# Moving the output transposes of step 4 one place later, and dropping the unread products ahead of them

## The chip, the cores and the metric
The kernel runs as one program on the 8 cores of one Trainium2 chip, two images of the batch of 16 on each core. The cores exchange nothing. The time is the device time of the slowest core, in microseconds (us).

## What is computed
The input is x of 16 x 128 x 32 x 32. Three blocks follow one another: a convolutional attention, a sparse attention stack of four layers, and a mixture of eight experts of which each token uses two. The change lies in the attention stack. One of its layers, on each image of 1024 tokens with 8 heads of 32 channels, is

```
h  = layernorm(x);  q, k, v = h@Wq, h@Wk, h@Wv;  g = sigmoid(h@Wg)
kc, vc = means of k and v over blocks of 4 tokens
pc = softmax(q.kc over the blocks before the token);      oc = pc @ vc
f  = softmax over the own block and the best other block;  of = f @ v
w  = softmax over the last two tokens;                     ow = w @ v
x  = x + (g0*oc + g1*of + g2*ow) @ Wo
```

After the second and the fourth layer comes x = x + leaky(layernorm(x)@W1 + b1)@W2 + b2. The product with `Wo` is the one that the change touches: its left side, the summed output of the three attentions, has tokens in its rows and must be transposed before it can be multiplied.

## The kernel before, in words
The attention stage is cut into 16 segments: 4 layers x 2 images x 2 halves of the blocks (`G` = 2). A segment holds 4 token tiles (`R` = 4), each in two units of four heads, so 8 units, and the stage has 128 units (`UNITS`). One step `s` of the main loop belongs to unit `s`. Segments of an even number score their queries against one chunk of 128 blocks, segments of an odd number against two, so their steps are longer.

Within step `s` TensorE (PE, lines 1379 to 1425) does, in this order: the jobs of place 0; at even steps the transposes of the block outputs of the tile before (`pvt`, L1388); the transposes of the exponentials (`e`, L1397), with the score products of the next unit between and behind them (L1326) and their mask (L1333); the jobs of place 1; the product with the block values (`pv`, L1412); the jobs of place 2; the gather of selected keys and values of the unit before (`gather`, L1360 and L1365); the running sum that keeps one candidate (`hot`, L1423 and L1424); the jobs of place 3. ScalarE (ACT, lines 1153 to 1204) reads the results out of PSUM in the same order: place 0, `pvt`, `e`, place 1, then the exponentials of the next unit (L1136), `pv`, place 2, the exponentials of the selection, the gathered values `v_sel` (L1197), `hot`, place 3. Copies out of PSUM that pass through the helper are all recorded on L1073. VectorE (DVE) does `candidates` (L1786), `largest` (L1777, which yields the bias of the exponentials), `add_terms` (L1849, which writes `o_tok`), in some steps the own block's scores and the residual sum (L1900), then `selected_products` (L1794) and the rest. GpSimd (POOL) does the weights and the terms.

What a segment does beside its units stands in two tables of (step, place): `HEAD` (L799) for the projections of the segment to come and `TAIL` (L798) for the output of the segment before. `TAIL`'s first entry places the job `ot`, the transposes of `o_tok` (L1281, eight of 128x128, evacuated by ACT in two copies into `oT`), its second the job `wo`, the product with `Wo` (L1286, 16 products), which waits for both copies. From the tables one list, `X_ORDER` (L830 to L838), is built; it sets the order of every job on PE and on ACT and gives each job in turn one of four PSUM banks, so a job waits until the fourth job before it has been read out (`free`, L1234).

`ot` waits until `o_tok` has its last tile. Ahead of that wait stands `keep_warm` (L1306 to L1309): 6 or 10 bf16 products of 128x512 (`WARM`, by the segment's parity) into the bank that the transposes then overwrite; nobody reads them. The tail of an even segment runs in an odd one and has 6 of them, the tail of an odd segment runs in an even one and has 10. The tail of the last segment, number 15, has no segment to follow and runs in the closing stage, at the places `(UNITS, 4 + n)`, which do not come from `TAIL`'s numbers.

Of the kernel before, what the change touches and what calls it, by code (L numbers as in the profile page):

```python
# [64 lines left out]
def tile_columns(t):  # L65

    g, r = divmod(t, R)
    return slice(r * NBLK + g * P, r * NBLK + (g + 1) * P)


def build(nc, x, constants, tri, iota8, nsa_w, ffn_w, conv_wq, conv_wp, conv_wkv, conv_bn,
          moe_w1, moe_w2, moe_rw, moe_b1, moe_b2, x1_store, out):
    ctx = ExitStack()
    with ctx:
# [687 lines left out]
        def unit(u):  # L762

            tile, a = divmod(u, CH)
            seg, r = divmod(tile, R)
            return seg, seg % G, r, a, R * (seg % G) + r

        def layer_of(seg):
            return seg // (IMAGES * G)

        def weights_of(seg):
            return w[:, layer_of(seg) % 2]
# [4 lines left out]
        def ffn_of(seg):  # L777
            return layer_of(seg) // (LAYERS // FFNS)
# [3 lines left out]
        def fht_side(seg):  # L782

            return (seg + 1) % G if seg + 1 < SEGS else seg % G

        def columns(g):

            return hT[:].rearrange("c (r n) -> c r n", r=R)[:, :, g * P:(g + 1) * P]
# [4 lines left out]
        def at(place, *jobs):  # L793
            JOBS.setdefault(place, []).extend(jobs)

        TAIL = ((4, 0), (4, 2), (6, 1), (6, 3), (7, 1), (7, 3))  # L798
        HEAD = (((-4, 3), "ht"), ((-3, 1), "qt 0"), ((-3, 2), "qt 1"), ((-2, 2), "kc"), ((-2, 2), "qk 0"),  # L799
                ((-2, 3), "qk 3"), ((-1, 1), "vg 3"), ((-1, 2), "vc"), ((-1, 2), "qk 1"), ((-1, 3), "vg 0"), ((0, 1), "qk 2"),  # L800
                ((0, 2), "vg 1"), ((0, 3), "vg 2"))
# [1 line left out]
        def jobs_at(u, place):  # L803
            return JOBS.get((u, place), [])


        for k in range(SEGS):
            nxt = PER * (k + 1)
            last = k == SEGS - 1
            places = [(UNITS, LAST_TAIL + n) for n in range(len(TAIL))] if last else [(nxt + n, place) for n, place in TAIL]  # L810
            at(places[0], ("ot", k, 0), ("ot", k, 1))
# [24 lines left out]
        STEADY = len(X_ORDER)  # L836
        for n in range(len(TAIL)):
            X_ORDER = X_ORDER + jobs_at(UNITS, LAST_TAIL + n)  # L838
# [18 lines left out]
        def evacuated(eng, key):  # L857

            if key[0] in DVE_KEYS:
                eng.wait_ge(xa_ready, UPDATES.index(key) + 1)  # L860
            else:
                eng.wait_ge(act_out, ACT_USE[key] + 1)
# [52 lines left out]
        for k in range(SEGS):  # L915
            g = k % G
            slot = 0
            for r in OWN_ORDER:
                t, n = R * g + max(r, 0), max(r, 0) + 1
# [86 lines left out]
            eng.wait_ge(vdot_pool, units)  # L1006

        PARTS = 2
        WARM = (6, 10)

        WHOLE_UNITS = (2 * CH, CH)

# [16 lines left out]
        def layers():  # L1029
            with nc.Block() as block:  # L1030
# [202 lines left out]
                def _(pe):  # L1233
                    def free(key):  # L1234

                        after = X_AFTER[X_USE[key]]
                        if after is not None:
                            read_out(pe, X_ORDER[after])
                        return x_bank(key)

                    def project(key):
                        name, seg, n = key
                        g, cur = seg % G, weights_of(seg)
                        bank = free(key)
                        if name in ("ht", "fht"):
                            if name == "fht":
                                pe.wait_ge(normed, R * (FFN_NORMS.index(seg) + 1))
                            elif seg >= G:
                                pe.wait_ge(head_normed, R * (HEAD_NORMS.index(seg) + 1))
                            rows = hn[:, R * g:R * (g + 1)] if name == "fht" or seg < G else hn_head  # L1250
                            for r in range(R):
                                last = nc.tensor.transpose(bank[:, r * P:(r + 1) * P], rows[:, r, :], ident)
                        elif name == "qt":
                            evacuated(pe, ("ht", seg, 0))
                            if seg % GROUPS == 0 and layer_of(seg) >= 2:
                                pe.wait_ge(w_loaded, 16 * (layer_of(seg) - 1))
                            last = nc.tensor.matmul(bank, cur[:, WQ + n * P:WQ + (n + 1) * P], columns(g), start=True, stop=True)
                        elif name == "kc":
                            pe.wait_ge(hm_ready, seg + 1)
                            for a in range(CH):  # L1260
                                last = nc.tensor.matmul(bank[:, a * P:(a + 1) * P], cur[:, WK + a * P:WK + (a + 1) * P],
                                                        h_mean[:, g * P:(g + 1) * P], start=True, stop=True)
                        elif name == "vc":
                            last = nc.tensor.matmul(bank[:, 0:HD], h_mean[:, g * P:(g + 1) * P], cur[:, WV:WV + HD],
                                                    start=True, stop=True)
                        elif name == "qk":
                            t = R * g + n
                            evacuated(pe, ("qt", seg, 1))
                            for a in range(CH):
                                nc.tensor.transpose(bank[:, a * P:(a + 1) * P], qT[:, a, t * P:(t + 1) * P], ident)  # L1270
                            last = nc.tensor.matmul(bank[:, HD:2 * HD], hT[:, tile_columns(t)], cur[:, WK:WK + HD], start=True, stop=True)
                        elif name == "vg":

                            last = nc.tensor.matmul(bank[:, 0:HD + 3 * H], hT[:, tile_columns(R * g + n)], cur[:, WV:WV + HD + 3 * H],
                                                    start=True, stop=True)
                        elif name == "ot":
                            if n == 0:
                                keep_warm(bank, WARM[g])
                            pe.wait_ge(o_ready, R * (seg + 1))
                            for r in range(R):  # L1280
                                last = nc.tensor.transpose(bank[:, r * P:(r + 1) * P], o_tok[:, r, n * P:(n + 1) * P], ident)  # L1281
                        elif name == "wo":
                            evacuated(pe, ("ot", seg, CH - 1))
                            for r in range(R):
                                for a in range(CH):
                                    last = nc.tensor.matmul(bank[:, r * C:(r + 1) * C], oT[:, a, r * P:(r + 1) * P],  # L1286
                                                            cur[:, WO + a * C:WO + (a + 1) * C], start=(a == 0), stop=(a == CH - 1))
                        elif name == "ff1":
                            evacuated(pe, ("fht", seg, 0))
                            last = nc.tensor.matmul(bank, f_all[:, ffn_of(seg), F1 + n * P:F1 + (n + 1) * P], columns(fht_side(seg)),  # L1290
                                                    start=True, stop=True)
                        elif name == "ff2":

                            pe.wait_ge(leaky_ready, CH * (FFN_SEGS.index(seg) + 1))
                            for r in range(R):
                                for a in range(CH):
                                    last = nc.tensor.matmul(bank[:, r * C:(r + 1) * C], z_buf[:, a, r * P:(r + 1) * P],
                                                            f_all[:, ffn_of(seg), F2 + a * C:F2 + (a + 1) * C],
                                                            start=(a == 0), stop=(a == CH - 1))
                        last.then_inc(x_full, 1)  # L1300

                    def project_all(u, place):
                        for key in jobs_at(u, place):
                            project(key)

                    def keep_warm(bank, count):  # L1306

                        for n in range(count):
                            nc.tensor.matmul(bank, identb[:], maskb[:], start=True, stop=True)  # L1309
# [68 lines left out]
                    for s in range(UNITS + 1):  # L1378
                        seg, g, r, a, t = unit(s)
# [46 lines left out]
                    for step, *of in FINISH:  # L1426
                        m = of[0] if of else 0
                        g = m % G
# [713 lines left out]
```

## Time and profile before

| | |
|---|---|
| device time, median of 3 runs | 1137.21 us (1135.55 to 1144.97) |
| profiled execution, span of the slowest core (core 5) | 1134.2 us |
| spans of the 8 cores | 1125.8 to 1134.2 us |
| unread products (L1309) | 128, 377 to 634 ns each by the profile |
| output transposes (L1281) | 128, median 273 ns by the profile |

Of the profiled execution the span is what is known of its time; the median of the runs stands 3.0 us above it. A single PE row shows a length with the pipeline's fill and drain in it, and rows overlap: what a group costs PE is the distance between its start and the start of the next. In a timeline row the two numbers are start and length in us from the start of the span, `xN` the number of instructions merged, and the bracket the idle time of the engine before the row and what ended it. The granted clock of PE (column PEclk) is a share of 2.4 GHz: 1.00 is 2.4 GHz, 0.50 is 1.2 GHz.

### The profile page before, as it was taken

How to read it: one execution, taken by the hardware profiler on the slowest of the kernel's cores; microseconds unless marked ns; L12 is line 12 of the kernel's file. 1: busy time of each engine (PE TensorE's matmuls, PEld its weight loads, DVE VectorE, ACT ScalarE, POOL GpSimd, SP SyncE). 2: the span in 40 equal slices, each digit the busy share in tenths (PEclk: the TensorE clock that was granted, in tenths of full speed). 3: DMA queues.
4: the chain of work that ended last, by engine and by line, in shares of the span. 5: the costliest groups of instructions: out<-in, count | busy, mean ns of one | idle time of the engine just before them, and what ended most of it. 6: DMA issues, size and time to landing. Idle time of an engine off the chain costs nothing.

```text
span 1134.2 us, 22780 instructions; the slowest of 8 cores (1125.8 to 1134.2 us)
## 1 busy us (share of the span) xinstructions
PE 1052.4 (93%) x7524; PEld 729.8 (64%) x7524; DVE 872.6 (77%) x1801; ACT 756.6 (67%) x2365; POOL 681.0 (60%) x1072
## 2 busy tenths in 40 slices
PE   4988999999999999889998999999999998998898
PEld 2755566766676677567766676667666765665676
DVE  4363778797878887878877887888788876788786
ACT  2345687868786868667776777787768775864343
POOL 2112557586758684958676767685768677576310
PEclk9989999999999999999998999999999998998999
DMA  4000000000000000000000000000000000001000
GB/s 128 1 19 28 1 10 2 11 1 11 1 10 1 30 1 11 1 11 1 7 5 6 25 2 11 5 7 2 10 6 6 2 10 1 30 1 56 1 19 20
DMA packets 8034, 14.53 MB, mean 13 GB/s; under 512 B 1208, under 2 KB 3968, under 8 KB 7792
## 3 DMA queue, kind: packets, MB, share of 16 engines
q1 hardware_dynamic: 7920, 13.08, 3.6%
q8 instruction: 63, 1.03, 0.4%
q14 instruction: 51, 0.42, 0.1%
HBM read 6.80 MB, written 2.10 MB: 8 GB/s over the span
## 4 chain that ended last, share of the span: by engine, by line
PE 39%; DVE 30%; ACT 15%; POOL 9%; issue 7%; DMA 1%; SPq 0%; DVEq 0%; POOLq 0%; ACTq 0%
ACT e_tok L1136 7%; PE ps L1365 6%; DVE neg_max L1777 5%; PE ps L1326 4%; PE ps L1397 4%; DVE hot L1786 3%; DVE prod L1794 3%; DVE lg L1800 3%; DVE o_tok L1849 2%; POOL own_prod L1517 2%; DVE kv_part L1026 2%; ACT v_sel L1197 2%; PE ps L1412 2%; PE ps L1490 2%; DVE lg L1856 2%
## 5 line engine op out<-in xcount | busy, mean ns | idle before, releaser
L1136 ACT ACTIVATE e_tok<-ps,neg_max 128x128 f32<-128x128 f32 (+1 forms) x384 | 156.5, 423 | 102.8 <-DVE neg_max L1777 102.8
L1365 PE MATMUL ps<-kv_part,hot 128*128 128x256 f32 x1152 | 188.4, 306 | 0.0
L1365 PEld LDWEIGHTS ps<-kv_part,hot 128*128 128x128 f32 x1152 | 155.2, 190 | 18.2 <-issue 10.4
L1326 PE MATMUL ps<-k_mean,big_a 32*128 32x256 f32 (+1 forms) x1024 | 153.8, 376 | 4.0 <-ACT e_tok L1136 3.4
L1794 DVE TENSOR_TENSOR prod<-ps,qs 128x512 f32<-128x512 f32 x128 | 87.7, 685 | 81.9 <-ACT v_sel L1197 81.4
L999 POOL TENSOR_TENSOR terms<-v_sel,pt 128x512 f32<-128x512 f32 x126 | 146.9, 1226 | 4.9
L1849 DVE TENSOR_REDUCE o_tok<-terms 128x256 f32<-128x1792 f32 (+1 forms) x64 | 141.2, 2207 | 1.1 <-POOL terms L1553 1.1
L1786 DVE TENSOR_SCALAR hot<-e_blk,e_top 128x512 bf16<-128x512 f32 x192 | 100.9, 534 | 36.9 <-ACT e_blk L1073 34.4
L1073 ACT ACTIVATE e_blk<-ps 128x512 f32<-128x512 f32 x192 | 116.5, 633 | 18.2 <-PE ps L1397 17.1
L1397 PE MATMUL ps<-const,e_tok 128*128 128x128 f32 x768 | 123.9, 284 | 0.9 <-ACT hot L1073 0.3
L1326 PEld LDWEIGHTS ps<-k_mean,big_a 32*128 32x128 f32 x1024 | 77.2, 184 | 53.4 <-issue 41.0
L1073 ACT ACTIVATE hot<-ps 128x512 fp32r<-128x512 f32 x192 | 111.2, 626 | 0.0
L1517 POOL TENSOR_TENSOR own_prod<-qs,kv 128x256 f32<-128x256 f32 (+1 forms) x64 | 105.7, 1662 | 5.8 <-ACT kv L1073 5.8
L1397 PEld LDWEIGHTS ps<-const,e_tok 128*128 128x128 f32 x768 | 84.1, 141 | 37.3 <-ACT hot L1073 13.9
L1360 PE MATMUL ps<-kv,hot 128*128 128x256 f32 x384 | 102.9, 391 | 0.0
L1197 ACT ACTIVATE v_sel<-ps 128x512 f32<-128x512 f32 x128 | 79.3, 620 | 21.5 <-PE ps L1365 13.2
L1777 DVE TENSOR_REDUCE neg_max<-ps 128x4 f32<-128x512 f32 (+1 forms) x96 | 90.9, 947 | 0.8 <-PE ps L1333 0.7
L1800 DVE TENSOR_REDUCE lg<-prod 128x16 f32<-128x512 f32 x128 | 87.8, 686 | 4.4
L1562 POOL TENSOR_TENSOR terms<-kv,pt 128x256 f32<-128x256 f32 (+1 forms) x64 | 89.6, 1401 | 0.1
L1625 POOL TENSOR_TENSOR sums<-sums,gates 128x24 f32<-128x24 f32 x64 | 15.0, 235 | 112.7 <-DVE sums L1826 111.7
L1136 ACT ACTIVATE e_tok<-ps,neg_last 128x256 f32<-128x256 f32 (+1 forms) x128 | 52.1, 421 | 41.8 <-DVE neg_last L1777 41.8
L1136 ACT ACTIVATION_READ_ACCUMULATOR e_tok<-ps,neg_max 128x1 f32 x384 | 79.6, 207 | 0.0
(241 smaller groups left out, 2306.2 us busy)
## 6 DMA issues: line engine op xcount, KB each, us to landing
kv_prev<-kv SPq DMA_DIRECT2D x16, 254.0 KB
w<-nsa_w SPq DMA_DIRECT2D x1, 1050.0 KB
w<-nsa_w SPq DMA_DIRECT2D x2, 525.0 KB, 3.7
kv<-x SPq DMA_DIRECT2D x2, 512.0 KB, 7.0
x_store<-v_sel SPq DMA_DIRECT2D x2, 512.0 KB, 2.6
qs<-x_store SPq DMA_DIRECT2D x2, 512.0 KB, 3.2
own_prod<-moe_w SPq DMA_DIRECT2D x2, 512.0 KB, 4.8
out<-kv SPq DMA_DIRECT2D x4, 256.0 KB, 2.0
```

The source lines that it names most:

```text
L999: return engine.tensor_tensor(terms[:, u // CH % 2, a * P:(a + 1) * P, 0:R].rearrange("p (h d) j -> p h j d", h=HC), v_sel[:, u % VSLOTS, ...
L1073: ins = nc.scalar.activation(dst, src, func, **kw)
L1136: nc.scalar.activation(e_tok[:, s % 2, h, 0:n], score(s, h), ACT.Exp, bias=max_of(s)[:, h:h + 1], accum_out=sums[:, t, 0, a * HC + h:a * H ...
L1326: last = nc.tensor.matmul(score(u, h), qT[rows, a, t * P:(t + 1) * P], k_mean[rows, seg // G % 2, a, 0:n], start=pair == 0, stop=False)
L1365: last = nc.tensor.matmul(dst, one, kv_part[:, c, part, a * HC + h, :], start=(c == 0 and part == 0), stop=(c == g and part == PARTS - 1))
L1397: last = nc.tensor.transpose(dst[:, h * P:(h + 1) * P], e_tok[:, s % 2, h, c * P:(c + 1) * P], ident)
L1517: nc.gpsimd.tensor_tensor(own_prod[:, slot:slot + n].rearrange("p j (h d) -> p j h d", h=H), q, keys, ALU.mult).then_inc(own_mul, 1)
L1777: nc.vector.tensor_reduce(max_of(u).rearrange("p (k b) -> p k b", k=PAIRS), scores(u), AX.X, ALU.max, negate=True).then_inc(negmax_ready, 1)
L1786: nc.vector.tensor_scalar(hot0[:, c, :], chunks(e_blk, u)[:, c, :], e_top[:, 0:1], None, ALU.is_ge).then_inc(hot0_ready, 1)
L1794: nc.vector.tensor_tensor(prod[:, u % 2], gathers[:, :, :, 0, :], q.unsqueeze(2).broadcast_to([P, HC, R, DH]), ALU.mult).then_inc(kdot_rea ...
L1800: nc.vector.tensor_reduce(lg[:, t, a * HC:(a + 1) * HC, R:2 * R], prod[:, u % 2], AX.X, ALU.add).then_inc(sel_ready, 1)
L1849: nc.vector.tensor_reduce(o_tok[:, r, :], terms[:, tile % 2, :, 0:terms_count(tile)], AX.X, ALU.add).then_inc(o_ready, 1)
```

## The change
`TAIL`'s first entry goes from place 0 to place 1 of the same step 4. With it `X_ORDER` changes, and so the order on PE and on ACT and the banks of step 4: `ot` comes behind `pvt`, behind the transposes of the exponentials and behind the next scores with their mask, and ahead of `pv`; its two copies on ACT come behind those of `pvt` and `e` and ahead of the next unit's exponentials. The 6 or 10 unread products ahead of `ot` are gone everywhere. The tail of segment 15 keeps its place and loses its 10 products.

```diff
-        TAIL = ((4, 0), (4, 2), (6, 1), (6, 3), (7, 1), (7, 3))
+        TAIL = ((4, 1), (4, 2), (6, 1), (6, 3), (7, 1), (7, 3))
...
         PARTS = 2
-        WARM = (6, 10)
...
                         elif name == "ot":
-                            if n == 0:
-                                keep_warm(bank, WARM[g])
                             pe.wait_ge(o_ready, R * (seg + 1))
                             for r in range(R):
                                 last = nc.tensor.transpose(bank[:, r * P:(r + 1) * P], o_tok[:, r, n * P:(n + 1) * P], ident)
```

## Rows read from the trace of the kernel before

**Rows 1.** The page: span, then busy time, share and instructions of each engine.

```profile
span 1134.2 us, 22780 instructions; the slowest of 8 cores (1125.8 to 1134.2 us)
PE 1052.4 (93%) x7524; PEld 729.8 (64%) x7524; DVE 872.6 (77%) x1801; ACT 756.6 (67%) x2365; POOL 681.0 (60%) x1072
```

**Rows 2.** Timeline of PE, tail of segment 0 (step 4 of segment 1).

```profile
178.21 1.46 PE L1309 MATMUL ps<-maskb,identb 128*128 128x512 bf16 x6
179.56 1.09 PE L1281 MATMUL ps<-const,o_tok 128*128 128x128 f32 x8
180.49 0.42 PE L1388 MATMUL ps<-const,pv_t 128*128 128x128 f32 x2
180.96 0.66 PE L1397 MATMUL ps<-const,e_tok 128*128 128x128 f32 x4
...
183.72 0.64 PE L1412 MATMUL ps<-e_blk,vc 128*32 128x128 f32 x16
184.29 2.05 PE L1286 MATMUL ps<-w,hn 128*128 128x128 f32 x16
```

**Rows 3.** Timeline of ACT, same stretch.

```profile
178.89 0.29 ACT L1073 ACTIVATE pv_t<-ps 128x128 f32<-128x128 f32 x1
...
180.75 1.13 ACT L1073 ACTIVATE hn<-ps 128x512 f32<-128x512 f32 x2
...
185.23 0.48 ACT L1136 ACTIVATE e_tok<-ps,neg_max 128x256 f32<-128x256 f32 x1 [1.76 <-DVE neg_max L1777]
```

**Rows 4.** Chain that ended last (start, length, what): its first piece off PE after 180.96.

```profile
219.76 0.61 ACT e_blk L1073
```

**Rows 5.** Timeline of PE, tail of segment 1 (step 4 of segment 2).

```profile
232.82 0.38 PE L1424 MATMUL ps<-hot,trib 128*128 128x512 bf16 x1 [0.41 <-DVE hot L1786]
233.04 2.32 PE L1309 MATMUL ps<-maskb,identb 128*128 128x512 bf16 x10
235.78 1.09 PE L1281 MATMUL ps<-const,o_tok 128*128 128x128 f32 x8 [0.43 <-DVE o_tok L1849]
...
237.03 0.49 PE L1326 MATMUL ps<-k_mean,big_a 32*128 32x128 f32 x4
...
239.15 2.05 PE L1286 MATMUL ps<-w,hn 128*128 128x128 f32 x16
```

**Rows 6.** Timeline of ACT, same stretch.

```profile
234.69 0.29 ACT L1073 ACTIVATE pv_t<-ps 128x128 f32<-128x128 f32 x1
...
242.96 0.60 ACT L1197 ACTIVATE v_sel<-ps 128x512 f32<-128x512 f32 x1 [1.20 <-PE ps L1360]
```

**Rows 7.** Chain that ended last, step 4 of segment 2.

```profile
236.84 1.78 POOL own_prod L1517
...
243.83 0.59 DVE prod L1794
```

**Rows 8.** Timeline of PE: two idle stretches close together; then a single one elsewhere.

```profile
477.49 0.41 PE L1388 MATMUL ps<-const,pv_t 128*128 128x128 f32 x2 [1.15 <-ACT pv_t L1073]
...
480.50 1.08 PE L1252 MATMUL ps<-const,hn 128*128 128x128 f32 x4 [0.85 <-POOL hn L1533]
...
1015.88 0.41 PE L1388 MATMUL ps<-const,pv_t 128*128 128x128 f32 x2 [1.70 <-ACT pv_t L1073]
```

**Rows 9.** Windows: length, busy us of PE, PEld, DVE, ACT, POOL; PEclk, DMA share, GB/s.

```profile
480.20:483.70 3.50, 3.20 (x19) 2.52 (x20) 0.90 (x2) 0.78 (x1) 3.42 (x3) 0.52 0.00 0
...
1016.50:1020.00 3.50, 3.50 (x38) 2.14 (x36) 1.90 (x5) 2.71 (x6) 3.08 (x4) 1.00 0.00 0
...
1040.10:1043.50 3.40, 3.40 (x13) 2.67 (x12) 1.07 (x3) 1.31 (x2) 2.41 (x9) 0.50 0.00 0
1043.50:1047.00 3.50, 3.50 (x11) 1.87 (x10) 3.08 (x3) 0.00 (x0) 3.39 (x2) 0.51 0.00 0
```

**Rows 10.** Timeline of PE, tail of segment 15 in the closing stage.

```profile
1046.29 2.66 PE L1309 MATMUL ps<-maskb,identb 128*128 128x512 bf16 x10
1049.54 1.09 PE L1281 MATMUL ps<-const,o_tok 128*128 128x128 f32 x8 [0.59 <-DVE o_tok L1849]
```

## The prediction, made before the changed kernel was run

> **What bounds the kernel now.** I read the page first. PE is marked busy for 93% of the span [rows 1], but that is a sum over stretches with different limits and says little about one job, so the chain of waits comes next, a segment at a time. In an odd segment, from the transposes of the exponentials in step 4 on, the chain holds PE and nothing else, from 180.96 us [rows 2] to 219.76 us [rows 4]: 38.8 us in which PE waits for nobody. What PE gains or loses at the head of this stretch reaches the next segment whole. In an even segment the same step is bounded elsewhere: the chain runs through GpSimd's product of queries and keys and then along VectorE to 243.83 us [rows 7], and PE is not on it. One edit, then, has two prices. The segments repeat this pattern: 8 tails of even segments (0, 2, ... 14) run in odd ones, 7 tails of odd segments (1, 3, ... 13) run in even ones, and the tail of segment 15 stands alone in the closing stage.
>
> **The change in an odd segment (8 tails).** Before: the unread products start at 178.21, the output transposes at 179.56, those of `pv_t` at 180.49, those of the exponentials at 180.96, `pv` at 183.72 and `wo` at 184.29 [rows 2]. The eight output transposes cost PE 180.49 - 179.56 = 0.93 us, or 0.116 us each.
>
> After: PE comes free of the running sum at about 178.4, where the unread products really began to stand in its way. The first thing in its queue is `pvt`, which waits for ACT's copy `pv_t`, done at 178.89 + 0.29 = 179.18 [rows 3]. Its two transposes take 0.23, so the exponentials start at 179.41, which is 1.55 us earlier. From there to `pv` is 183.72 - 180.96 = 2.76, so the output transposes start at 182.17 and end at 183.10. `o_tok` was ready at about 179.5, so they wait for nothing. `pv` takes 0.57, and PE reaches `wo` at 183.67. But `wo` waits for two copies on ACT. The first can start when four transposes are done, at 182.17 + 0.47 + 0.1 = 182.74; the two take 1.13 [rows 3], so `wo` starts at about 183.9, not at 184.29. Gain: 0.4 us a tail. Its bounds: if ACT comes late by that much again, nothing; if the copies were free, 184.29 - 183.67 = 0.62. Eight tails give -3.2 us, with ends at 0 and -5.0.
>
> The Trainium skill (TensorE: Matmul & The Clock Gate, Back-to-back issue gap) gives about 81 ns a product for a sustained stream of this width. The row gives 116 ns for these f32 transposes; by the page's figure the eight would cost 0.65 us and the eight tails would gain about 2 us more, but the measured row decides.
>
> ACT: the two copies (1.13 us) now stand ahead of the next unit's exponentials and of the copy of `pv`. ACT is free of its two `hot` copies at 180.9 (there the first `hn` copy of the output begins, 180.75 by the profile's overlap) [rows 3]; `pvt` and two `e` copies of some 0.55 us end near 182.4, the two new ones at 183.87. The exponentials wait for VectorE until 185.23 and ACT was idle for 1.76 us ahead of them [rows 3]: the copies are hidden by that wait. Without that cover each tail would pay 1.13 us. VectorE is not sped up by the earlier `e`: its reciprocals, which wait for GpSimd, stand ahead of `candidates` in its queue. POOL and SP are passed by nothing, and the change issues no DMA. The banks change, but each new fourth predecessor is read out before its bank is asked for. The next writer of `o_tok` waits for the output transposes, two steps' worth of VectorE work later; moving them by 3 us does not reach it.
>
> **The change in an even segment (7 tails).** Here `pvt` starts at 234.69 + 0.29 = 234.98 [rows 6] and the first score products, at 237.03 before [rows 5], at 235.21. From there to `wo` is 239.15 - 237.03 = 2.12, plus 0.93 for the moved transposes: 238.26. The copies end later: the transposes start some 0.3 (eight `pv` products, half of the 0.57 above) ahead of 237.33, at about 237.0, so the second copy ends at 237.0 + 0.57 + 1.13 = 238.7, and `wo` starts then, 0.45 earlier. That is worth nothing: VectorE takes up the gathered values at 243.83 [rows 7] whatever they do, and ACT has them at 242.96 + 0.60 = 243.56 [rows 6], a slack of 0.27 that grows to 0.7. Sum: 0.
>
> What goes is PE's cover. Before, PE was idle 0.41 and 0.43 us with ten products between [rows 5]; after, it is idle 0.41 and then from about 233.2 to 234.98, 1.8 us, so 2.2 us within 2.6. The trace has two neighbours. Idle stretches of 1.15 and 0.85 us close together [rows 8] are followed by a granted clock of 0.52, which is the lower level, for 3.5 us [rows 9]. A single one of 1.70 [rows 8] is followed by 1.00 [rows 9]. The new pattern lies between them, nearer to the first. I take a fall in half of the seven tails.
>
> The Trainium skill (TensorE: Matmul & The Clock Gate, Why this matters for your kernels) advises against idle gaps between bursts of products, since the throttle then returns. That speaks against this change, and the rows just named bear it out in one of two cases.
>
> The price of a fall: in 3.5 us at the lower level PE does half its work (the four transposes of [rows 8] at 480.50 take 1.08 where a set of four took 0.66 [rows 2]), a loss of 1.75 us, less the slack of 0.7: 1.05. Its ends: 0, if the fall meets idle time; and 2.7, if it lasts the 6.9 us that two windows in the closing stage show [rows 9], 3.4 less 0.7. Taken: 3.5 tails at 1.0 = +3.5 us.
>
> **The last tail.** It keeps its place. Its ten products fill PE from 1046.29, and `ot` waits for VectorE until 1049.54 [rows 10]. Without them nothing is waited for less, but PE is idle for 3.2 us, longer than anything above, and I take it that the clock falls. The output's transposes and `wo` are on the chain here. At the lower level `wo`, 2.05 long [rows 5], costs 2 us more, and half of the eight transposes some 0.5 to 0.7: 0 to +2.7. I take +1.7, one stretch's loss.
>
> **Sum.** -3.2 + 0 + 3.5 + 1.7 = +2.0 us on the profiled execution's 1134.2 [rows 1]; the median shown, 1137.21, stands 3.0 above that span, and the difference is carried over to it: 1139.2 us. A measurement of this kernel can tell about 1%, 11.4 us, from no change; my forecast is no change.
>
> **The rivals.**
> *The clock holds everywhere.* Then only the gain is left: 1137.2 - 3.2 = 1134.0. For it: the single idle stretch of 1.70 us that nothing followed. Against it: the pair that was followed, and the longer idle time at the end. 0.35.
> *The clock falls in every even segment and stays down for 6.9 us.* The place is steps 4 and 5 of segments 2, 4, ... 14; the price is 2.7 each, 18.9 for seven, with 2.7 at the end and -3.2: +18.4, 1155.6 us, slower. It decides beyond 1% once (11.4 + 3.2 - 1.7) / 2.7 = 4.8, so five of seven tails, pay in full. For it: PE's idle time is there in each of the seven. Against it: the fall after the pair of [rows 8] lasted 3.5 us, not 6.9, and PE has more work in the steps that follow than there. 0.08.
> *The earlier start is worth all of its 1.55 us in each odd segment*, because the moved transposes and the copies vanish in waits that I don't see: -12.4, 1124.8. Against it: PE has no wait in those 38.8 us [rows 4], so the 0.93 must show. 0.03.
> *Nothing is gained in odd segments, either*: `wo` behind its two copies eats the 0.4. That replaces one wait by another and gives 1137.2, or 1142.4 with the falls of the forecast. It includes the case that the move is void as it is for the last tail. 0.07.
>
> **The numbers.** The forecast has 0.47. Its own spread: -5.0 to 0 for the odd tails, 0 to 7 falls at 1.05 in the even ones, 0 to 2.7 at the end. The range is 1130 to 1147: down to the held clock with the larger gain and the scatter of runs, up to all seven falls at the usual length with little gain. Faster by over 1% needs the third rival or an unseen gain beside the first: 0.05. Slower by over 1% is the second rival and a little of the forecast's tail: 0.09. Within 1%: 0.86.
>
> **What would show it.** In the timeline of the odd tails: exponentials' transposes about 1.0 us after the running sum, where it was 2.6; output transposes right behind the mask without a wait; `wo` about 0.4 us earlier against the step's start. In the even tails: an idle stretch of about 1.8 us ahead of `pv_t`'s transposes, the step's length unchanged where the clock stays at 1.00 and about 1 us longer where it reads 0.5. In the closing stage: 0.5 over `wo`. It would be wrong if ACT's idle time ahead of the exponentials in the odd tails is gone, if VectorE in the even ones starts its candidates earlier than before, or if the stretch after an odd tail no longer has PE alone on the chain.

## The result: 1.4% slower, and the profile after

The changed kernel takes 1152.17 us (1151.1 to 1153.87, four runs), the kernel before 1136.38 us in the same comparison. The ratio is 1.0136, with a 95% interval of 1.0081 to 1.0191. That lies above the range of the prediction, whose forecast was no change at 1139.2. It lies close to the second rival (the clock falls in every even segment), which was given 1155.6 us and a chance of 0.08. In some executions one die is slower and shows a lower mean clock; the ratios leave these out, and single stages are compared beside the times.

The page of the changed kernel, beside [rows 1]: the span, the busy times, the clock row of the 40 slices (each digit the granted clock in tenths).

```profile
span 1151.4 us, 22540 instructions; the slowest of 8 cores (1142.5 to 1151.4 us)
PE 1047.9 (91%) x7396; PEld 735.0 (64%) x7396; DVE 875.4 (76%) x1801; ACT 758.1 (66%) x2365; POOL 681.0 (59%) x1072
PEclk9888999979998999999988999899989998998899
```

The clock row of the kernel before:

```profile
PEclk9989999999999999999998999999999998998999
```

128 products are gone, and PE's busy time has fallen by 4.5 us where 128 products at some 0.22 us each (1.35 for the six of [rows 2]) should have taken 28 us with them. Some of what is left has become slower. The other engines are busy as before, so the 17 us between the spans are waiting and slower products. In the clock row the dents below 9 now come again and again.

**Where the time went.** The table is worked out from all eight cores of a profiled run. The attention stage is counted from the end of VectorE's maximum of unit 0 to that of unit 127, the closing stage from there to the end of ScalarE's last copy. A fall is a stretch at a granted clock of 0.50, the lower of the two levels. "In step 4" counts the seven even tails on eight cores, 56 places in all. "At the handover" counts the last step of an even segment and the first of the next odd one, for the five of these without a feed-forward tail nearby, 40 places.

| | attention stage, median (us) | segments 2 / 4 / 10 / 12 | closing stage, median | falls in step 4 | at the handover |
|---|---|---|---|---|---|
| before | 924.9 | 51.8 / 51.8 / 51.8 / 51.8 | 110.2 | 0 of 56 | 2 of 40 |
| after | 937.1 | 54.5 / 54.1 / 52.6 / 53.6 | 112.7 | 55 of 56 | 20 of 40 |

The attention stage accounts for +12.2 us and the closing stage for +2.5. That is 14.7 of the 15.8 us between the medians. In the attention stage a core now spends 67 us at the lower clock on average, where it spent 24. At the three handovers that the table leaves out (segments 6, 8 and 14) falls went the other way, from 22 of 24 places in their last two steps to 11.

**An even tail.** The timeline of PE on core 7 in step 4 of segment 2, which answers to [rows 5]:

```profile
226.51 0.38 PE L1421 MATMUL ps<-hot,trib 128*128 128x512 bf16 x1 [0.42 <-DVE hot L1783]
228.80 0.66 PE L1385 MATMUL ps<-const,pv_t 128*128 128x128 f32 x2 [1.92 <-ACT pv_t L1072]
...
230.12 1.11 PE L1394 MATMUL ps<-const,e_tok 128*128 128x128 f32 x4
...
232.30 1.91 PE L1278 MATMUL ps<-const,o_tok 128*128 128x128 f32 x8
234.14 0.66 PE L1409 MATMUL ps<-e_blk,vc 128*32 128x128 f32 x8
234.99 2.25 PE L1283 MATMUL ps<-w,hn 128*128 128x128 f32 x16 [0.19 <-ACT hn L1072]
```

The same core in windows (length, busy us of PE, PEld, DVE, ACT, POOL, then the clock):

```profile
226.90:228.70 1.80, 0.00 (x0) 0.00 (x0) 1.80 (x2) 1.71 (x11) 1.80 (x5) 0.99 0.00 0
228.70:232.10 3.40, 3.30 (x16) 2.16 (x17) 2.21 (x5) 2.06 (x6) 3.40 (x4) 0.50 0.00 0
232.10:235.50 3.40, 3.21 (x20) 2.45 (x19) 2.97 (x5) 1.85 (x7) 2.82 (x7) 0.50 0.00 0
235.50:239.00 3.50, 3.50 (x25) 3.15 (x24) 1.92 (x9) 0.91 (x6) 3.35 (x5) 1.00 0.02 5
```

The idle stretch is 1.92 us and follows one of 0.42. PE executes nothing in it, and at its end the clock goes to 0.50 and stays there for 6.8 us. The transposes of the exponentials have a length of 1.11 instead of 0.66, the eight output transposes 1.91 instead of 1.09. VectorE, on the same core, shows what that does to the chain of [rows 7]:

```profile
237.28 0.69 DVE L1897 TENSOR_TENSOR xa<-ps,xa 128x512 f32<-128x512 f32 x1 [1.55 <-PE ps L1283]
...
239.64 0.69 DVE L1791 TENSOR_TENSOR prod<-ps,qs 128x512 f32<-128x512 f32 x1 [0.48 <-ACT v_sel L1196]
```

The same two instructions before, on core 5:

```profile
241.97 0.68 DVE L1900 TENSOR_TENSOR xa<-ps,xa 128x512 f32<-128x512 f32 x1
...
243.75 0.66 DVE L1794 TENSOR_TENSOR prod<-ps,qs 128x512 f32<-128x512 f32 x1
```

Before, VectorE ran through this stretch without a wait. Now it waits 1.55 us for `wo` and 0.48 us for the gathered values, which makes 2.03. PE was off the chain here with some slack, and a clock of one half used the slack up.

**An odd tail.** The timeline of PE on core 4 in step 4 of segment 1, which answers to [rows 2]:

```profile
178.82 0.41 PE L1385 MATMUL ps<-const,pv_t 128*128 128x128 f32 x2 [0.94 <-ACT pv_t L1072]
...
181.73 1.04 PE L1278 MATMUL ps<-const,o_tok 128*128 128x128 f32 x8
182.69 0.64 PE L1409 MATMUL ps<-e_blk,vc 128*32 128x128 f32 x16
183.59 2.02 PE L1283 MATMUL ps<-w,hn 128*128 128x128 f32 x16 [0.26 <-ACT hn L1072]
```

And of ACT, which answers to [rows 3]:

```profile
182.37 1.08 ACT L1072 ACTIVATE hn<-ps 128x512 f32<-128x512 f32 x2 [0.71 <-PE ps L1278]
184.44 0.47 ACT L1135 ACTIVATE e_tok<-ps,neg_max 128x256 f32<-128x256 f32 x1 [0.99 <-DVE neg_max L1774]
```

The order is the predicted one. The output transposes wait for nothing, `wo` waits 0.26 us for its copies, and ACT's copies end ahead of the exponentials, which still wait 0.99 us for VectorE. The clock doesn't fall after 0.94 us of idle time, and segments 1 and 11, which have no fall of their own, take 59.8 us for 60.0 before.

**The last tail**, on core 4:

```profile
1059.82 1.78 PE L1278 MATMUL ps<-const,o_tok 128*128 128x128 f32 x8 [2.83 <-DVE o_tok L1846]
1062.39 3.75 PE L1283 MATMUL ps<-w,hn 128*128 128x128 f32 x16 [0.78 <-ACT hn L1072]
```

After 2.83 us without work PE takes 3.75 us for the 16 products with `Wo` instead of 2.05, and the wait before the transposes is the same one as in [rows 10], for `o_tok`.

### The profile page after: what moved, and what is told of

It is laid out like the page before. It is cut to its first block, busy times and chain, and to the rows that moved or that the text cites. A ratio compares the mean times of both kernels' runs of the same rounds, so it can differ in the third digit from the quotient of the medians.

```text
span 1151.4 us, 22540 instructions; the slowest of 8 cores (1142.5 to 1151.4 us)
## 1 busy us (share of the span) xinstructions
PE 1047.9 (91%) x7396; PEld 735.0 (64%) x7396; DVE 875.4 (76%) x1801; ACT 758.1 (66%) x2365; POOL 681.0 (59%) x1072
## 4 chain that ended last, share of the span: by engine, by line
PE 46%; DVE 25%; ACT 14%; issue 7%; POOL 6%; DMA 1%; SPq 0%; DVEq 0%; ACTq 0%; POOLq 0%
ACT e_tok L1135 7%; PE ps L1362 6%; PE ps L1323 6%; DVE neg_max L1774 5%; PE ps L1394 5%; DVE hot L1783 3%; PE ps L1283 3%; DVE prod L1791 3%; DVE lg L1797 3%; PE ps L1487 2%; PE ps L1273 2%; PE ps L1270 2%; PE ps L1330 2%; ACT v_sel L1196 2%; PE ps L1409 1%
## 5 line engine op out<-in xcount | busy, mean ns | idle before, releaser
L1323 PE MATMUL ps<-k_mean,big_a 32*128 32x256 f32 (+1 forms) x1024 | 160.3, 390 | 4.0 <-ACT e_tok L1135 3.4
L1394 PE MATMUL ps<-const,e_tok 128*128 128x128 f32 x768 | 127.6, 291 | 0.6 <-ACT hot L1072 0.3
L1323 PEld LDWEIGHTS ps<-k_mean,big_a 32*128 32x128 f32 x1024 | 80.5, 192 | 55.6 <-issue 42.1
L1394 PEld LDWEIGHTS ps<-const,e_tok 128*128 128x128 f32 x768 | 87.2, 145 | 35.8 <-ACT hot L1072 14.0
L1421 PE MATMUL ps<-hot,trib 128*128 128x512 bf16 x192 | 73.8, 384 | 7.4 <-DVE hot L1783 7.3
```

The costliest lines, as they stand in the source:

```text
L1323: last = nc.tensor.matmul(score(u, h), qT[rows, a, t * P:(t + 1) * P], k_mean[rows, seg // G % 2, a, 0:n], start=pair == 0, stop=False)
L1394: last = nc.tensor.transpose(dst[:, h * P:(h + 1) * P], e_tok[:, s % 2, h, c * P:(c + 1) * P], ident)
```

## The experiments

Theory A: PE's idle time ahead of `pv_t`'s transposes (and ahead of the last tail) lets the granted clock fall, and the lower clock is the whole loss. Theory B: the new order costs by itself, by the two copies on ACT or by the banks. The experiments put unread products back in different places, into the bank that the next transposes overwrite anyway.

**All three places covered.** `cover_all`, and the same kernel again as `cover_all_again`; `COVER` is (8, 4), so 8 products in even and 4 in odd segments. The main lines of the edit:

```diff
                             dst = free(("pvt", s // CH - 1, 0))
+                            if s % PER == 4 and s > PER:
+                                keep_warm(dst, COVER[g])
                             evacuated(pe, ("pv", s - 1, 0))
...
                         elif name == "ot":
+                            if n == 0 and seg == SEGS - 1:
+                                keep_warm(bank, 10)
```

> The changed order, with unread bf16 products of 128x512 put back into the idle time that the change opened: 8 in even and 4 in odd segments at the head of step 4, into the bank of pv_t's transposes and ahead of their wait, and 10 ahead of the last tail's wait. Theory A (PE's idle time lets the granted clock fall, and the lower clock is the whole loss): no fall in step 4 of an even segment, even segments back at 51.8 us, odd ones at 59.8, closing stage back at 110.2 us after the last maximum, time of before less 8 x 0.2 = about 1135 us. Theory B (the new order itself costs, by ACT's two copies ahead of the exponentials or by the banks): even segments stay at 53 to 55 us and the time at about 1150.

> The same kernel as the first with all three covers, since three of its timed runs were disturbed. Theory A: 0 to 1.6 us under the kernel before; theory B: over 1150 us.

Measured: of the first, two of four runs count, 1141.05 and 1142.41 us beside 1140.14 for the kernel before. The second has a ratio of 1.0011 (0.9992 to 1.0030). Falls in step 4: 0 of 56 in each. Attention stage: 924.4 and 926.9 us. In the second, closing stage 110.2 or 110.3 on five cores. The order is that of the changed kernel, so theory B is out with both of its causes, and for the falls in step 4 theory A stands. The expected gain of 1.6 us didn't show in the time, though segments 1 and 3 take 59.7 us. The handovers tell why: 14 and 17 falls of 40 places, where the kernel before has 2, at about 1.8 us each on the chain. These falls come with the new order, as is shown further down.

**Even segments alone covered.** `COVER = (8, 0)`, nothing at the end.

> The changed order with 8 unread products ahead of pv_t's transposes in the even segments alone; none in odd ones, none at the end. Theory A: the seven falls in even segments are gone and the one over the last tail stays, so even segments at 51.8 us, odd at 59.8, closing stage at 112.7: before - 1.6 + 2.5 = about 1137.3 us. If the odd segments' 0.9 us of idle time mattered too, falls show there and the time is over 1140. Theory B: about 1150.

Measured: ratio 1.0028 (1.0002 to 1.0055), which is +3.2 us where +0.9 was expected; falls in step 4: 0 of 56; attention stage 924.8, closing stage 112.8. The timeline of core 0 in step 4 of segment 2:

```profile
231.72 0.38 PE L1424 MATMUL ps<-hot,trib 128*128 128x512 bf16 x1 [0.44 <-DVE hot L1786]
231.94 1.89 PE L1307 MATMUL ps<-maskb,identb 128*128 128x512 bf16 x8
233.93 0.44 PE L1388 MATMUL ps<-const,pv_t 128*128 128x128 f32 x2
...
237.82 2.02 PE L1284 MATMUL ps<-w,hn 128*128 128x128 f32 x16 [0.47 <-ACT hn L1073]
```

The window behind the products:

```profile
233.40:236.80 3.40, 3.30 (x26) 2.24 (x24) 2.73 (x5) 2.79 (x10) 3.40 (x5) 1.00 0.00 0
```

Eight products end as `pv_t` arrives, and the clock reads 1.00. `wo` even waits 0.47 us for its copies, and the segment still takes 51.8: that wait is off the chain. The odd segments, uncovered, take 59.8 us with no fall in step 4, so their 0.94 us of idle time costs 0.1 us at most (59.7 with the four products). What is left of the loss is the 2.5 us of the closing stage.

**Half the cover.** `COVER = (4, 0)`.

> 4 unread products instead of 8 ahead of pv_t's transposes in even segments: 0.9 of the 1.9 us idle time covered, some 1.0 left plus the 0.4 ahead. If the fall needs the whole stretch, the even segments are back at 51.8 us; if it goes by the share left idle, some of the seven tails fall and cost 0.8 to 2.1 us each. One look: count the falls on the eight cores.

Measured, in one run: falls in step 4: 0 of 56. The timeline of core 0, then the window behind it:

```profile
226.61 1.02 PE L1307 MATMUL ps<-maskb,identb 128*128 128x512 bf16 x4
228.61 0.44 PE L1388 MATMUL ps<-const,pv_t 128*128 128x128 f32 x2 [0.97 <-ACT pv_t L1073]
```

```profile
228.40:231.80 3.40, 3.19 (x32) 2.40 (x32) 2.40 (x5) 2.79 (x9) 3.40 (x4) 1.00 0.00 0
```

An idle stretch of 0.97 us after one of 0.44 leaves the clock alone, one of 1.92 after 0.42 did so in one place of 56. Four products of 0.86 us together are as good as eight in step 4. At the handovers this kernel has falls in 20 of 40 places.

**The last tail alone covered.** The 10 products at the end, none elsewhere.

> The changed kernel with the 10 unread products kept ahead of the last tail alone. Theory A: the attention segments as in the changed kernel (even ones 52.6 to 55 us, seven falls), and the closing stage back from 112.7 to 110.2 us: 2.5 us of the loss, about 1149.5.

Measured, in one run: 1152.33 us; falls in step 4: 56 of 56; attention stage 938.4; closing stage 110.3. The stages came out as expected. The time is 3 us over the expectation, a miss. In part that is the closing stage: the slowest core is number 7, where (as on core 6) the clock fell over the last tail in spite of the ten products, and the closing stage is still 112.7; on the six others it is 110.2 or 110.3. Ten products are 2.2 us of a wait whose length depends on the clock before it, and that made the closing stage worth the last two experiments.

**The order of before without the products.** `WARM = (0, 0)`.

> The order of before, without the unread products. Theory A: PE is idle 2.5 us ahead of the output transposes of even segments and over 3 at the end, the clock falls in all seven even tails, and the output transposes, pv_t's and the exponentials' all run behind it at the lower level: as slow as the changed kernel or slower, 1152 to 1160 us. Theory B: the products cost and give nothing, so 1136 us as before.

Measured: ratio 1.0221 (1.0160 to 1.0282) against the changed kernel's 1.0136 (1.0081 to 1.0191). The two intervals overlap, so the stage decides: 949.6 us of attention against 937.1. Falls in step 4: 45 of 56, and 29 of them last 10.2 us, a length that the changed kernel doesn't have there. At the handovers: 1 of 40. The timeline of PE on core 0, then of VectorE:

```profile
230.30 1.94 PE L1281 MATMUL ps<-const,o_tok 128*128 128x128 f32 x8 [2.68 <-DVE o_tok L1849]
...
236.22 3.52 PE L1286 MATMUL ps<-w,hn 128*128 128x128 f32 x16
```

```profile
235.18 1.00 DVE L1786 TENSOR_SCALAR hot<-e_blk,e_top 128x512 bf16<-128x512 f32 x1 [1.61 <-ACT e_blk L1073]
```

This puts the changed order in its place. With no products at all it is the better of the two: the exponentials no longer stand behind the output transposes, so VectorE's `candidates` (L1786) aren't late, as they are here by 1.61 us. An even segment without products takes 55.9 us in the old order and 54.5 in the new. Odd segments take 60.0 us with the six products and without, so there the products cost nothing and their removal gave nothing; the 0.2 us of the changed kernel come from the order.

**The products moved with the transposes.** `TAIL` as changed, `WARM` as before, so that the products stand behind the mask.

> The new order with the 6 or 10 unread products kept directly ahead of the output transposes, so behind the mask. Theory A: the idle 1.9 us ahead of pv_t's transposes stays uncovered and the products come some 1.8 us later; falls stay in most even segments, and in odd ones the 6 products now lie on PE's unbroken stretch: 8 x (1.3 - 0.2) = +9 us, and 0 to 10 more for falls: 1145 to 1155 us. Theory B: as the changed kernel plus the products, over 1155.

Measured: ratio 1.0342 (1.0300 to 1.0385), 39 us slower where 9 to 19 was expected. The timeline of core 0 in step 4 of segment 2, then the window of the products:

```profile
230.00 0.41 PE L1388 MATMUL ps<-const,pv_t 128*128 128x128 f32 x2 [1.92 <-ACT pv_t L1073]
...
232.00 4.01 PE L1309 MATMUL ps<-maskb,identb 128*128 128x512 bf16 x10
```

```profile
232.10:235.50 3.40, 3.40 (x10) 1.21 (x8) 1.82 (x5) 0.00 (x0) 2.90 (x6) 0.50 0.00 0
```

Products that come after the idle time mostly don't prevent the fall (45 of 56 places); they run under it, take 4.01 us instead of 2.32 and fill no wait, so all of it delays the output transposes, `pv` and `wo`. Odd segments take 61.1 us, 1.3 more than the 59.8 without products, which is the price expected of the six. The even ones, at 55.7 us, are what was underestimated: on the two cores where segment 4 or 12 has no fall at all it still takes 53.6 for 51.8, so 1.8 us are the ten products' own.

**The closing stage.** `cover_close`: all three places, with 14 products at the last tail, and 16 more ahead of the experts' first product. `cover_close26`: `COVER = (8, 0)`, the same 16, and 26 at the last tail.

```diff
                             if k == 0:
+                                keep_warm(ps[:, 0, :], 16)
                                 pe.wait_ge(experts_loaded, 32)
```

> The cover of all three places (8, 4, and now 14 unread products ahead of the last tail), and 16 more in the closing stage ahead of the first product of the experts, where PE was idle 3.7 us in every trace so far. If PE's idle time there is what lets the clock fall over the closing stage's head, the stage reads 1.00 from there on and takes 108 to 109.5 us after the last maximum in place of 110.2; the time is 1 to 2 us under that of the kernel before. If the fall there hits work that waits anyhow, it stays at 110.2 and the time at that of before less 1.

> As the kernel with 16 products in the closing stage, but with 26 in place of 14 ahead of the last tail and none in odd segments. In the last run the clock stayed at 1.00 ahead of the last tail, so 14 products were done in 3.2 us of a wait of 6.2, PE was idle for 3.1 and the fall came over the output transposes and the product with Wo: 114.1 us in place of 110.2. Theory A: 26 products (5.6 us) fill that wait, no fall there, and the closing stage takes 110.2 us or less; the time equals that of before or is up to 2 us under it. If the stage stays at 112 to 114 us, what is lost there isn't the clock over the last tail.

Measured: the first is slower than before, 1.0051 (1.0034 to 1.0067), with 114.1 us in the closing stage; the second is level, 1.0009 (0.9985 to 1.0033), with 110.3 on three cores, 111.8 on three, and more on cores 0 and 1, whose clock was 0.81 for most of the stage. Core 0 of the first (the trace has 13 of the 14 products):

```profile
1037.19 3.18 PE L1309 MATMUL ps<-maskb,identb 128*128 128x512 bf16 x13
1043.44 1.25 PE L1281 MATMUL ps<-const,o_tok 128*128 128x128 f32 x8 [3.07 <-DVE o_tok L1852]
1045.48 3.76 PE L1286 MATMUL ps<-w,hn 128*128 128x128 f32 x16 [0.78 <-ACT hn L1073]
```

Core 4 of the second:

```profile
1035.39 5.77 PE L1309 MATMUL ps<-maskb,identb 128*128 128x512 bf16 x26
1041.63 1.09 PE L1281 MATMUL ps<-const,o_tok 128*128 128x128 f32 x8 [0.47 <-DVE o_tok L1852]
1043.56 2.02 PE L1286 MATMUL ps<-w,hn 128*128 128x128 f32 x16 [0.83 <-ACT hn L1073]
```

The cover that was added earlier kept the clock up, PE was early at the last tail, its 14 products were over 3.07 us before `o_tok` came, and the fall moved from where it cost nothing to over the output transposes and `wo`. In the kernel before the fall lies ahead of the last tail [rows 9], the stage takes 110.2 us with it, and without any fall (core 4 above) it takes 110.3: that fall was free. None of the kernels beats the one before.

## Why the prediction was wrong

**Right: the two kinds of tail, and who is on the chain at full clock.** The places, the order in the rows, the idle stretch of 1.8 us (1.92 measured), the unhurried VectorE in even segments and ACT's cover ahead of the exponentials in odd ones are as said.

**The odd tails were mis-sized, 0.4 us forecast and 0.2 measured.** `pvt` started 0.14 later than the end of ACT's copy would let it, and `wo` waited 0.26 for its copies where 0.2 was allowed. Both come from the time between an end on one engine and the start on the other, which the sum set at 0.1 for the first copy and at nothing elsewhere. Eight tails make 1.6 us in place of 3.2.

**The step that failed is the number of falls.** I placed the new pattern, 1.8 us after 0.41, between two neighbours [rows 8] and took half of the seven tails. It fell in 55 of 56 places: so it behaved like the first neighbour throughout. I read the neighbours on the slowest core alone. Over all eight cores the trace of before bears both out: the pair of 1.15 and 0.85 us at the end of segments 6 and 8 is followed by a fall in 15 of 16 places, the single stretch of 1.7 to 1.9 at four handovers in 1 of 32. But the pattern nearest to the new one, 0.47 and then 1.84 us at the first handover, has a fall on 1 of 6 cores, and would have argued for the wrong side. So the count alone wouldn't have saved the step: placing a stretch by its idle time was the error. The runs say the same elsewhere. The order of before without products is idle for 2.7 us in step 4, longer than the changed kernel, and falls less often, in 45 of 56 places. What else decides is open.

**The length of a fall was the second miss.** Taken as 3.5 us; 28 of the 55 last 3.4 us and 27 last 6.8. By length the price was near: for the short one 1.05 us was forecast and 0.8 to 1.2 measured (52.6 in segment 10, 53.0 in segments 2 and 4 on core 0, for 51.8), for the long one 2.7 and 2.1 (segment 2 on core 4, 53.9 for 51.8, where no other fall is in it).

**What was not in the sum at all: falls at the handover**, 20 of 40 places against 2. On core 7 PE is idle 1.58 us ahead of the projections there, where it was 1.68 before without a fall, and the clock falls. Timeline of core 7 before, timeline after, then window after:

```profile
254.75 0.44 PE L1270 MATMUL ps<-const,big_a 128*128 128x128 f32 x2 [1.68 <-ACT pv_t L1073]
```

```profile
251.33 0.44 PE L1269 MATMUL ps<-const,big_a 128*128 128x128 f32 x2 [1.58 <-ACT pv_t L1072]
```

```profile
252.50:255.90 3.40, 3.40 (x15) 1.90 (x12) 2.44 (x6) 1.72 (x5) 1.97 (x6) 0.51 0.00 0
```

Segment 2 with such a fall takes 55.0 us and segment 3 behind it 60.6 to 60.8, without one 53.9 and 59.7 (cores 2, 5 and 6 against 3 and 4): about 2 us for each. They come with the new order, not with the removed products: every kernel with the transposes at place 1 has them, in 7 to 22 of 40 places, whatever products it has and with or without falls in step 4, while the order of before has 2 with its products and 1 without. Why the order brings them is open, as the idle stretch is no longer than before. Covering that stretch wasn't tried.

**The last tail was mis-sized**, 1.7 us forecast and 2.5 measured (112.7 for 110.2), inside its bound of 2.7. `wo` took its full 3.75 us at the lower level, and the transposes 1.78.

With the measured counts and prices the prediction's own sum comes close, as an estimate. For each core: falls in step 4, (28 x 0.8 + 27 x 2.1) / 8 = 9.9; at the handover, (20 - 2) / 8 = 2.25 more at 2 us, 4.5; the end 2.5; less 1.6 in the odd tails: 15.3 us, beside 15.8 between the medians. That is in part luck. The two prices are those of segments 2 and 10; on cores without another fall in the segment, a long fall cost 0.9 us in segment 6 and a short one nothing in segment 8, while the handovers that the count leaves out cost time there (segment 8 takes 61.6 us with one and 59.4 without). The second rival had the right mechanism and the right count of falls in step 4. That its time came within 4 us is luck as well: it priced them at 18.9 us for 9.9, and had nothing at the handovers.

The Trainium skill (TensorE: Matmul & The Clock Gate, Why this matters for your kernels) was cited against the change: it advises against idle gaps of PE between bursts of products. It means gaps longer than any in step 4, and there the measurement decides: 2.3 us of idle time in two pieces were enough.

## What to carry to other kernels

Products that nobody reads can be work: before they go, ask what PE does in the wait that they fill, and put them into the new wait when the order changes. They helped here only ahead of the idle stretch's end; behind it they ran at the lower clock, ten of them in 4.01 us instead of 2.32. An engine off the chain has slack at full clock, not at half, and a fall costs what of PE's work lies on the chain under it, from nothing (the closing stage before) to 2.5 us (the same stage after). When a case hangs on whether the clock falls, count it over all cores of the trace, not on the slowest, and don't read it off the length of the idle stretches: run the kernel with and without cover.

## What the runs showed of the hardware that was not expected

Idle stretches of 0.42 and 1.92 us close together were followed by a granted clock of 0.50 in 55 of 56 places, and of 0.44 and 0.97 in 0 of 56. But 0.47 and 1.84 us at the first handover were followed by it on 1 of 6 cores before and 0 of 6 after, and 1.29 and 1.83 us at the end of segment 14 on 5 of 6 before and on 1 of 6 after (a third stretch, some 4 us ahead of these, was 0.9 us before and 0.8 after). Stretches of nearly the same length had different outcomes at different places and times. Falls in the attention stage last 3.4, 6.8 or 10.2 us. Two neighbouring cores of a die, while its other two never read 0.81, ran 71 to 76 us of the closing stage at 0.81 in four of the traced runs (in `cover_close26` 119.8 us for the stage on core 0, and 110.3 on cores 4 to 6). Keeping the clock up at one place can make the next wait longer, so that a fall moves rather than goes.
